# The next batch's attention placed between the V and the O products of each batch

### What does this kernel compute?

```
# x: 4 batches x 512 rows x 512; ctx: 4 x 512 x 512; K = 8 experts of rank R = 64
x = x + tanh(g_xattn) * (fp8(layernorm(x)) @ fp8(ctx) + mask)   # fp8: quantise and undo, scale from the max of all
y = layernorm(x)
h = relu(y @ W1 + b1)
alpha = softmax(h @ W2 + b2)
out = x + tanh(g_ffn) * sum_k alpha_k * (y @ V_k^T) @ U_k^T
```

### What does the change do?

TensorE's program for a batch becomes hidden, V (with the logits in between), attention of the next batch, O. The banks of the attention are renumbered and the waits that protect banks are set anew. VectorE adds the attention after the last low half of z, and takes the norms and the low halves of y after that; ScalarE makes all of z's high halves before y.

```diff
--- before.py
+++ after.py
@@ -108,7 +108,7 @@
 
         bank = [stack.enter_context(nc.psum_tensor(f"bank{n}", [P, 512], F32)) for n in range(8)]
         h_bank = [bank[0], bank[1], bank[2], bank[3]]
-        a_bank = [bank[4], bank[5], bank[6], bank[0]]
+        a_bank = [bank[5], bank[6], bank[0], bank[4]]
         v_bank = [bank[1], bank[2], bank[3], bank[4]]
         o_bank = [bank[5], bank[6], bank[0], bank[1]]
         vt_bank = [bank[0], bank[1], bank[2], bank[3]]
@@ -381,9 +381,10 @@
                     relu_h(b, c)
                 exp_low(b)
                 for t in range(T):
-                    if ahead:
+                    hi_z(b, t)
+                if ahead:
+                    for t in range(T):
                         split_y(b + 1, t, 5 + b)
-                    hi_z(b, t)
                 if ahead2:
                     scale_halves(1, b + 2)
                     scale_halves(0, b + 2)
@@ -651,14 +652,7 @@
                     quantise_x(b + 1)
                 if b == 0:
                     v_lo()
-                if ahead:
-                    for t in range(T):
-                        add_attn(b + 1, t)
-                    last_attn_stats(b + 1)
-                    spread_stats(b + 1)
                 softmax_down(b)
-                if ahead:
-                    norms(4 + b, b + 1)
                 softmax_up(b)
                 weigh(b, 0)
                 weigh(b, 1)
@@ -670,8 +664,15 @@
                 lo_z(b, 3)
                 if ahead:
                     for t in range(T):
+                        add_attn(b + 1, t)
+                    last_attn_stats(b + 1)
+                    spread_stats(b + 1)
+                    add_ffn(b, 0)
+                    norms(4 + b, b + 1)
+                    for t in range(T):
                         lo_y(b + 1, t)
-                add_ffn(b, 0)
+                else:
+                    add_ffn(b, 0)
                 add_ffn(b, 1)
                 if ahead2:
                     quantise_ctx(b + 2)
@@ -700,19 +701,28 @@
                 if t == 0:
                     pe.wait_ge(cq_ready, 2 * b + 2)
                     if b >= 2:
-                        pe.wait_ge(z_ready, T * (b - 2) + 4)
-                    elif b == 0:
-                        pe.wait_ge(qscale_ready[0], 2)
-                elif t < 3:
+                        pe.wait_ge(result_ready, T * (b - 2) + 1)
+                    elif b:
+                        pe.wait_ge(x1_ready, 1)
+                    else:
+                        pe.wait_ge(qscale_ready[1], 1)
+                elif t == 1:
                     if b >= 2:
-                        pe.wait_ge(result_ready, T * (b - 2) + t)
-                    elif b == 0:
-                        pe.wait_ge(wscale_ready if t == 2 else qscale_ready[1], 1)
-                else:
+                        pe.wait_ge(result_ready, T * (b - 2) + 2)
+                    elif b:
+                        pe.wait_ge(x1_ready, 2)
+                    else:
+                        pe.wait_ge(wscale_ready, 1)
+                elif t == 2:
                     if b:
                         pe.wait_ge(relu_ready, C * (b - 1) + 1)
                     else:
                         pe.wait_ge(vt_out, 1)
+                else:
+                    if b:
+                        pe.wait_ge(z_ready, T * b)
+                    else:
+                        pe.wait_ge(qscale_ready[0], 2)
                 pe.wait_ge(xq_turned[t], 16 * (b + 1))
 
             def attn_product(b, t, c):
@@ -751,10 +761,8 @@
             def v_products(b, t, first_logit=None, n_logits=0, after=0):
                 if t < 3:
                     pe.wait_ge(relu_ready, C * b + t + 2)
-                elif b + 1 < B:
-                    pe.wait_ge(x1_ready, T * (b + 1) + 1)
-                elif b:
-                    pe.wait_ge(x1_ready, T * b + 1)
+                else:
+                    pe.wait_ge(x1_ready, T * (b + 1))
                 if b == 0 and t == 0:
                     pe.wait_ge(v_lo_ready, 1)
                 rows = tile_cols(t)
@@ -774,12 +782,9 @@
 
             def o_products(b, t):
                 pe.wait_ge(z_turned[t], 16 * (b + 1))
-                if t < 2:
+                if t < 3:
                     if b + 1 < B:
-                        pe.wait_ge(x1_ready, T * (b + 1) + t + 2)
-                elif t == 2:
-                    if b + 1 < B:
-                        pe.wait_ge(x1_ready, T * (b + 1) + 4)
+                        pe.wait_ge(x1_ready, T * (b + 1) + t + 1)
                 else:
                     pe.wait_ge(z_ready, T * b + 1)
                 if b == 0 and t == 0:
@@ -822,28 +827,18 @@
             for b in range(B):
                 for e in range(C):
                     hidden(b, e)
+                if b == 0:
+                    pe.wait_ge(u_lo_ready, E)
+                v_products(b, 0, 0, 6, 6)
+                v_products(b, 1, 6, 10)
+                v_products(b, 2)
+                v_products(b, 3)
                 if b + 1 < B:
-                    n = 0
                     for t in range(T):
                         attend(b + 1, t)
-                        if t == 1:
-                            pe.wait_ge(relu_ready, C * (b + 1))
-                            if b == 0:
-                                pe.wait_ge(u_lo_ready, E)
                         for c in range(C):
                             last = attn_product(b + 1, t, c)
-                            if c == C - 1:
-                                last.then_inc(attn_ready, 1)
-                            if t:
-                                logit_product(n)
-                                n += 1
-                    v_products(b, 0, 12, 4)
-                    v_products(b, 1)
-                else:
-                    v_products(b, 0, 0, 6, 6)
-                    v_products(b, 1, 6, 10)
-                v_products(b, 2)
-                v_products(b, 3)
+                        last.then_inc(attn_ready, 1)
                 for t in range(T):
                     o_products(b, t)
 _INS = ["x", "ctx_2048", "mask_Bx1xS2_ff0", "g_xattn", "g_ffn", "L0_ffn_U", "L0_ffn_V", "L0_ffn_W1", "L0_ffn_b1",
```

### Where does the old version spend its time?

How to read it: one execution, slowest core, us unless ns; L and a number is a source line. 1 busy time by engine, 2 the same in 40 slices (tenths; PEclk the granted TensorE clock), 3 DMA queues, 4 the chain that set the end, 5 groups by cost and what they waited for, 6 DMA issues and landing times.

```text
span 242.0 us, 2350 instructions
## 1 busy us (share of the span) xinstructions
PE 167.8 (69%) x813; PEld 85.7 (35%) x813; DVE 155.9 (64%) x276; ACT 108.6 (45%) x142; POOL 28.7 (12%) x32
## 2 busy tenths in 40 slices
PE   5600001500830099999889999997999998999794
PEld 2100001400220034764334484443475443466341
DVE  2388399999695679685798186799068572003622
ACT  0209838098546994129952207991213900221300
POOL 1103999300002000010000001000001000000000
PEclk9999999965795559999999999999999999999999
DMA  4899993001300801303793300696400689000552
GB/s 136 286 364 386 387 283 72 0 0 23 65 0 15 158 3 24 63 0 63 150 224 108 65 3 3 120 188 213 87 0 0 89 161 272 0 3 1 108 151 87
DMA packets 55757, 26.39 MB, mean 109 GB/s; under 512 B 48577, under 2 KB 48577, under 8 KB 55745
## 3 DMA queue, kind: packets, MB, share of 16 engines
q1 hardware_dynamic: 54256, 26.22, 41.8%
q10 hardware_dynamic: 1490, 0.03, 0.4%
HBM read 11.57 MB, written 4.19 MB: 65 GB/s over the span
## 4 chain that ended last, share of the span: by engine, by line
PE 40%; DVE 21%; DMA 13%; ACT 12%; issue 4%; POOL 4%; SPq 3%; ACTq 1%; DVEq 0%; POOLq 0%
PE bank L746 6%; PE bank L747 6%; DMA W<-in_L_ffn_W 6%; PE bank L748 6%; DMA zT<-zhl 5%; PE bank L719 5%; PE bank L765 4%; DVE amax L435 4%; PE bank L790 3%; PE bank L792 3%; PE bank L791 3%; ACT yhl L320 3%; PE bank L723 3%; DMA yT<-yhl 3%; ACT xn L321 3%
## 5 line engine op out<-in xcount | busy, mean ns | idle before, releaser
L765 PE MATMUL bank<-VT_hi,yT 128*128 128x512 f16 x128 | 39.8, 379 | 0.0
L746 PE MATMUL bank<-yT,W_hi 128*128 128x512 f16 x64 | 25.5, 398 | 18.7 <-DMA yT<-yhl 16.8
L327 ACT ACTIVATE hT<-bank,b,wdown 128x512 f32<-128x512 f32 x16 | 12.4, 778 | 44.3 <-PE bank L748 44.3
L404 DVE BATCH_NORM_STATS2 bn<-x 128x6 f32<-128x512 f32 x32 | 20.7, 683 | 9.7 <-DMA x<-in_x 9.7
L261 POOL TENSOR_TENSOR root<-ve,minus_half 128x4 f32<-128x4 f32 (+1 forms) x7 | 8.2, 1167 | 152.7 <-DVE ve L412 152.7
L790 PE MATMUL bank<-UT_hi,zT 128*128 128x512 f16 x64 | 24.3, 379 | 2.6 <-DMA zT<-zhl 2.5
L719 PE MATMUL bank<-cq,xqT 128*128 128x512 f16 x64 | 21.0, 403 | 6.8 <-DMA xqT<-xq 5.4
L804 PE MATMUL bank<-ident,yT 128*128 128x128 f32 x16 | 3.6, 422 | 31.6 <-ACT VT_hi L301 31.6
L747 PE MATMUL bank<-yT,W_hi 128*128 128x512 f16 x64 | 25.5, 398 | 0.0
L748 PE MATMUL bank<-yT,W_lo 128*128 128x512 f16 x64 | 25.3, 395 | 0.0
L791 PE MATMUL bank<-UT_lo,zT 128*128 128x512 f16 x64 | 24.3, 379 | 0.0
(11 more groups left out here) (84 smaller groups left out, 267.1 us busy)
## 6 DMA issues: line engine op xcount, KB each, us to landing
cx<-in_ctx SPq DMA_DIRECT2D x4, 1024.0 KB, 15.4
out<-x SPq DMA_DIRECT2D x16, 256.0 KB, 2.4
x<-in_x SPq DMA_DIRECT2D x3, 1024.0 KB, 13.6
x<-in_x SPq DMA_DIRECT2D x2, 512.0 KB, 5.1
hT<-in_L_ffn_W SPq DMA_DIRECT2D x1, 1024.0 KB, 16.3
yT<-in_L_ffn_V SPq DMA_DIRECT2D x1, 1024.0 KB, 14.2
zT<-in_L_ffn_U SPq DMA_DIRECT2D x4, 256.0 KB, 8.5
xqT<-xq SPq DMA_TRANSPOSE x16, 2.5
```

The costliest lines, as they stand in the source:

```text
L404: link(v.bn_stats(bn[:, b, t, :], x[:, b * T + t, :]))
L746: mm(h_bank[e][:, :], W1_hi[:, c, cols], hi[:, c, :], start=(c == 0), stop=False)
L765: last = mm(v_bank[t][:, :], s[:, c, :], m[:, c, :], start=(n == 0), stop=(n == 3 * C - 1))
```

### How fast was the old version?

| what | value |
|---|---|
| time, median of 3 runs | 242.48 us (242.46 to 243.69) |
| the profiled execution: its time, its span | 243.87 us, 242.0 us |
| TensorE, VectorE, ScalarE busy | 167.8, 155.9, 108.6 us |
| hidden products of batches 1, 2, 3 start at | 126.85, 165.24, 203.62 us |
| hidden products of batches 0, 1, 2 end at about | 98.15, 137.2, 175.6 us |
| ScalarE: one tile of y (two operations, start to start) | 1.42 us |
| ScalarE: one half of the context scaled (two operations, start to start) | 2.08 us |
| VectorE: one half shifted, one half unshifted (start to start) | 1.14 to 1.2 us each |
| hidden products, start to start: 84.73 to 90.65 us; after that | 0.43 us; 0.22 us |
| O products of one batch | 10.4 us |
| transpose of one tile of y, issue to landing, median | 3.3 us |

### What was expected?

TensorE, nearly always busy, was taken as the bound, so new waits for y and the context's quantisation count in full: 242.5 + 21.7 (distances) + 7.5 (clock) = 271.7 us; predicted 271.5 us, range 263 to 276.

### What happened to the run time?

The kernel now needs 11.1% more time.

The changed kernel takes 269.74 us (median of 4 runs, 269.06 to 271.06) against 242.88 us for the kernel before (4 runs beside it): a ratio of 1.1108, 95% interval 1.105 to 1.1166, or some 27 us more. The profiled execution took 269.24 us, its span is 267.4 us against 242.0.

A forecast was written before the change was run, and what follows sets the result against it.

The forecast's parts named there:

- new waits count in full: TensorE from the second batch on: nearly always busy, idling only about 1 us before hidden products, so every opened wait counts.
- The chain from the start of V: From V: 14.9 us to z's last low half, additions and statistics 5.1, 2.5 to first y, y ends at 28.2.
- The quantisation of the context: First two batches: ScalarE's scaling 4.2 us, VectorE's shift 1.2, unshifts 2.3, third result 0.75; hidden products at about 37 us.
- the third distance: V to next hidden products, only transport after y: last low half 0.7 us, transpose 3.3, start at about 32.4 us.
- The added distances: Stretches up to the next hidden products, before 28.7, 28.0 and 28.0 us, grow by 8.3, 9.0 and 4.4, together 21.7.
- The clock: TensorE's products after the three idle stretches run at reduced clock, costing 2.5 us per gap, 7.5 in all.
- The wait for a turned z: TensorE's wait for the first turned z, 1.0 us in the first batch, would be filled by attention.
- the forecast's case for the other side: y chain and context's quantisation, some 16 us, hide behind O's 10.4, attention fills z's wait: about 241.5 us; faster 0.01.

### Why was the prediction right?

Main cause: y of the next batch, and with it the next hidden products, needs the attention. Moved behind V, the attention is added only after the last low half of z, and statistics, norm, y, transposes and the quantisation of the context then run one after the other with little but the O products beside them. So the three stretches from V to the next hidden products are 20.8 us longer than their counterparts before, and the products behind the new idle stretches lose 5.4 us at half clock. With TensorE's order and banks of the changed kernel, but y taken early from x without the attention, the time was 243.42 us against 243.20 for the kernel before, where the change itself costs some 27 us.

- TensorE idled only about 1 us between batches, so new waits count in full: right. The three new holes of 10.15, 10.14 and 5.83 us stand in the time; the forecast said about 10, 10 and 6.
- The chain from the start of V: forecast 14.9 us to the last low half of z, 5.1 for additions and statistics, 2.5 to the first y, 28.2 to the end of y. Measured in batch 0, from V's start at 97.15: 14.9, 5.1 (111.96 to 117.09), 2.5 (to 119.59), and 28.1 (125.24). The operations of this chain took as long as before; only their place changed. That is why rows of the kernel before could be summed.
- The quantisation of the context, ahead of the third result on VectorE, sets the end in two of the batches: forecast about 37 us from V's start, measured 36.7. With all four results added ahead of the quantisation the changed kernel took 260.87 us, so the quantisation is worth 8.9 us.
- In the third distance, without a context to quantise, the transposes of y end the wait: forecast 32.4 us, measured 32.4.
- The added distances: forecast 8.3, 9.0 and 4.4 (21.7 us), measured 7.8, 8.7 and 4.4 (20.8 us). The terms behind the forecast's 37 us sum to 36.65, so rounding added about 0.3 us twice, and its first distance before was taken as 28.7 us where this count gives 28.9.
- The clock: forecast 2.5 us for each hole, 7.5 in all; measured 2.3, 1.5 and 1.6 us, 5.4 in all. This was the term off by most. It was scaled from the one place of the kernel before where products start after a long idleness, and there about 14 ran at half clock; after the new holes it was some 11, 7 and 7. That one place was no measure of all: at the start of batch 0, after idle stretches of 13.3 to 14.5 us, the five traces of the new order have some 7 to 14 such products. With TensorE kept busy through the holes by products that nobody reads, the time was 264.34 us, again 5.4 us less. The Trainium skill, "TensorE: Matmul & The Clock Gate", Part 1, gives starts 426.7 ns apart for 512 columns at 1.2 GHz and 215.7 ns at 2.4 GHz; the trace agrees, with 0.43 and 0.22 us.
- The wait for a turned z, 1.0 us in the first batch, would be filled by attention, as the forecast's case for the other side had it: it is gone. (It was the second tile of z and not the first: 12 O products, all of the first tile, run ahead of it in the kernel before.) But a wait of 0.91 us before V took its place there. The profile names ScalarE's relu as its releaser, yet V also needs the low half of V's weights, which VectorE finished at 97.01, 0.14 us before V's start; attention used to stand ahead of that wait, and in two kernels made from the changed one the profile names the weights' low half itself, for 0.33 and 0.35 us. The forecast had not counted it. It cost little here: the hidden products of batch 0 lost 1.5 us at half clock instead of 2.9, and the two together make the stretch up to V 0.28 us shorter.

The spans add up: the first hidden products started 0.56 us earlier and took 0.28 us less up to V, the distances grew by 20.8 us and the clock took 5.4, together 25.4 us, which is 267.4 less 242.0. That the first two belong to the change is not shown. The medians differ by more, 26.9 us, as the profiled execution of the kernel before took 243.87 us, 1.0 above its median, and that of the changed kernel 0.5 below. The forecast's growth was 29.2 us; the 3.8 us too many are 2.1 of clock, 0.9 of distances and 0.8 that lay ahead of V and were not counted.

What the prediction called the strongest way to the other side, some 16 us of y chain and the quantisation fitting beside the O products, did not come about: O takes 10.4 us, and from the start of O to the next hidden products it was 20.7, 20.7 and 16.3 us.

The Trainium skill, "Perfetto Trace Analysis", Optimization Strategy, says that where the most contended engine changes over time, interleaving the stretches may help. This case agrees, seen from the other side: in the first hole ScalarE was busy 9.97 of 10.15 us and TensorE not at all, while in the 26.6 us before it TensorE was nearly always busy and ScalarE only 6.8 us; the order before, which ran the two beside one another, is 27 us faster.

### What carries over to other kernels?

When a block of products is moved, ask who consumes it and what of TensorE's work is left between its end and the next use; the producer of the longest chain belongs first, even if a short wait (here 1 us for z) stays open. Then walk down each in-order engine from the moved consumer: work that only happens to be queued ahead of the release of a bank (here the quantisation, 4.6 us of VectorE and its waits for ScalarE) is part of the chain. Idle stretches of TensorE cost more than their length; here 26 us of holes took 5.4 us more in slow products.

### What did the runs show of the hardware that was not expected?

- After idle stretches of 10.15, 10.14 and 5.83 us the half clock lasted for some 11, 7 and 7 products, after 15.51 us in the kernel before for 14, and after 14.49 us at the same place of the changed kernel for 7. The recovery did not go by the length of the idleness: two equal holes cost 2.3 and 1.5 us.
- The clock fell behind two short waits close together. In the kernel that took y from x without the attention, TensorE idled 1.43 us, worked 1.04 us, idled 1.12 us, and the next 3.2 us had a granted clock of 0.51, as the window shows. A single wait of 1.52 us later in the same run, one of 1.82 us in the kernel with both edits (results first, TensorE kept busy), and waits of about 1 us in the kernel before were followed by full clock.

```profile
112.40:115.97 3.57, 1.04 (x4) 0.34 (x5) 3.41 (x7) 2.74 (x4) 0.00 (x0) 0.97 0.77 147
115.97:119.20 3.23, 3.23 (x8) 1.14 (x9) 1.88 (x3) 3.23 (x4) 0.00 (x0) 0.51 1.27 162
```

Why these two did it and the single ones did not was not tested.
